# Second projection: a GpSimd copy with columns outermost for the right operand, and left and right operands of adjacent squares in turn

## The chip, the cores and the metric

One core of one Trainium2 chip runs the whole program. The metric is device time in microseconds (us), the median over the runs; lower is better.

## The reference, cut to what matters

The input `x` is 384 x 384 positions of 128 channels. Two layers follow each other; the change touches only the second one:

```
x = x + triangle(groupnorm(x))              # layer 0: two gated operands, mixed over k, layer norm, gate
y = groupnorm(x)                            # layer 1
left  = einsum('ikd,ed->ike', y, Wa) + ba
right = einsum('kjd,ed->kje', y, Wb) + bb
x = x + y + einsum('ikd,kjd->ijd', left, right)
```

So both operands of the last product are projections of the same array `y`. In `left` the summed index k is the column of `y`, in `right` it is the row.

## The kernel before, in words

The program runs in stages that follow one another: weights and statistics (`stats0`), the first projection (`project0`), the first mix (`mix`), the join (`join0`), the second projection (`project1`) and the second mix. Each stage is one block in which every engine has its own instruction stream; semaphores join the streams.

`project1` cuts the 384 x 384 positions into SQUARES = 9 squares of 128 x 128. A square is read from memory in G = 8 groups of IB = 16 rows (`x`, f32, a ring of XR = 4 buffers of 1 MiB). ScalarE scales a quarter of a group (QT = 4 rows, 512 elements a partition) to f16 (`yh`, line 1309) and VectorE computes the rest that f16 lost (`yl`, line 1334; its two tensor inputs `x` and `yh` both lie in SBUF). `yh` and `yl` hold a whole square each and are doubled, so that the next square is split while this one is projected.

TensorE takes `yh` and `yl` as the weights (the stationary operand), one row or column of the square at a time, and the 128 x 128 projection matrices as the moving operand. Every batch is one PSUM bank: one matmul of 512 columns adds the constant part (line 1287), then come four times three matmuls of 128 columns (high times high, high times low, low times high, lines 1294 to 1296). A square has 64 batches: first all 32 batches of the left operand, in which the weights are the rows `yh[k][:, t, :]` (128 adjacent elements), then all 32 of the right operand, in which they are the columns `yh[k][:, :, t]` (128 elements 256 bytes apart). The right batches also write their bank through `spread`: each matmul writes every fourth f32 of it. I call these the left half and the right half of a square.

ScalarE copies every bank to the f16 stage buffer (line 1319), VectorE writes what that copy lost next to it (line 1342), and SyncE stores each full stage buffer of 1 MiB (`store_stage`, line 1366) and loads the next rows of `x` (line 1251). TensorE may begin a batch when VectorE is done with the batch eight before it in the ring of eight banks (`v_lo`). The splits of the next square are laid between the copies: after every second batch one quarter is split on ScalarE and on VectorE. GpSimd has no work in this stage.

The order on each engine is written out by hand in `body(q, k, more)` of each stream, with `squares` looping over the squares. SyncE issues all DMAs of the stage from one queue, in the order of its program: a load after every second store.

Of the kernel before, what the change touches and what calls it, by code (L numbers as in the profile page):

```python
# [29 lines left out]
C = 128  # L30
GROUP = 4
NG = C // GROUP
IB = 16
# [1157 lines left out]
def project1(nc, p):  # L1191
# [6 lines left out]
    G = 128 // IB  # L1198
    with ExitStack() as ctx:
        sb = lambda n, s, d: ctx.enter_context(nc.sbuf_tensor("sq_" + n, s, d))  # L1200
        XR, SR = 4, 4
        x = [sb(f"x{k}", [C, IB, 128], F32) for k in range(XR)]
        yh = [sb(f"yh{k}", [C, 128, 128], F16) for k in range(2)]
        yl = [sb(f"yl{k}", [C, 128, 128], F16) for k in range(2)]
# [4 lines left out]
        x_lo = p.sem("sq_x_lo")  # L1209
        projected = p.sem("sq_projected")  # L1210
# [4 lines left out]
        BATCHES = 2 * G * B  # L1215
# [3 lines left out]
        def squares(engine, body):  # L1219

            body(0, 0, True)
            with engine.Fori(0, (SQUARES - 3) // 2) as i:
                body(2 * i + 1, 1, True)
                body(2 * i + 2, 0, True)
            body(SQUARES - 2, (SQUARES - 2) % 2, True)
            body(SQUARES - 1, (SQUARES - 1) % 2, False)
# [5 lines left out]
        def rows_of(y, g, m):  # L1232
            return y[:, g * IB + m * QT:g * IB + (m + 1) * QT, :]

        def half_of(g, half, m):
            tile = stage[g % SR][:, :, :]
            if g < G:
# [3 lines left out]
        def bank_of(g, n):  # L1241
            if g < G:
                return bank[n % 8][:, :, :].rearrange("p i (h c) -> p i h c", c=CH)
            return spread(n).rearrange("p i (h c) -> p h c i", c=CH)

        with nc.Block() as block:
            @block.sync
            def _(sp):
                def load(q, g):
                    it, kt = q // KT, q % KT  # L1250
                    sp.dma_start(x[g % XR][:, :, :],
                                 p.x1[:, it * 128 + g * IB:it * 128 + (g + 1) * IB, kt * 128:(kt + 1) * 128]
                                 ).then_inc(loaded[g % XR], 16)

                def store(q, g):
                    it, kt = q // KT, q % KT
                    sp.wait_ge(v_lo, q * BATCHES + (g + 1) * B + LO0)
                    parts, rows, blk = (p.b_parts, it, kt * G + (g - G)) if g >= G else (p.a_parts, kt, it * G + g)
                    store_stage(sp, stage[g % SR], parts, rows, blk).then_inc(stored[g % SR], 16)


                for f in range(G + XR - 1):
                    if f >= XR:
                        sp.wait_ge(x_lo, B * (f - XR + 1))
                    load(f // G, f % G)
                for q in range(SQUARES):
                    for g in range(2 * G):
                        f = (q + 1) * G + g // 2 + XR - 1
                        if g % 2 == 0 and f < SQUARES * G:
                            sp.wait_ge(x_lo, B * (f - XR + 1))  # L1270
                            load(f // G, f % G)
                        store(q, g)
# [4 lines left out]
            def _(pe):  # L1277
                def body(q, k, more):
                    for g in range(2 * G):
                        right = g >= G  # L1280
                        wh, wl = (p.lbh, p.lbl) if right else (p.lah, p.lal)
                        if not right:
                            pe.wait_ge(x_lo, q * (G * B) + B * (g + 1))
                        for m in range(B):
                            n = g * B + m
                            pe.wait_ge(v_lo, q * BATCHES + (n + 1))
                            pe.matmul(bank[n % 8][:, :, :].rearrange("p i c -> p (i c)"), lhsT=p.half_ones[:, :],
                                      rhs=p.kap1[:, 2 * int(right), :], start=True, stop=False)
                            for u in range(QT):
                                t = (g % G) * IB + m * QT + u  # L1290
                                hi = yh[k][:, :, t] if right else yh[k][:, t, :]
                                lo = yl[k][:, :, t] if right else yl[k][:, t, :]
                                dst = spread(n)[:, u, :] if right else bank[n % 8][:, u, :]
                                pe.matmul(dst, lhsT=hi, rhs=wh[:, :], start=False, stop=False)
                                pe.matmul(dst, lhsT=hi, rhs=wl[:, :], start=False, stop=False)  # L1295
                                last = pe.matmul(dst, lhsT=lo, rhs=wh[:, :], start=False, stop=(u == QT - 1))  # L1296
                            last.then_inc(projected, 1)
                squares(pe, body)

            @block.scalar  # L1300
            def _(act):
# [3 lines left out]
                def split(q, k, g, m):  # L1305
                    at = slice(m * QT, (m + 1) * QT)
                    if m == 0:
                        act.wait_ge(loaded[g % XR], (q * (G // XR) + (g // XR + 1)) * 16)
                    act.activation(rows_of(yh[k], g, m), x[g % XR][:, at, :], ACT.Copy,  # L1309
                                   scale=p.st1[:, 0:1]).then_inc(x_hi, 1)  # L1310

                def body(q, k, more):
                    for g in range(2 * G):
                        for m in range(B):
                            n = g * B + m
                            if m == 0:
                                act.wait_ge(stored[g % SR], (q * (2 * G // SR) + (g // SR + 1)) * 16)
# [145 lines left out]
```

## Time and profile before

| | us |
|---|---|
| median of 3 runs | 4654.02 (4642.85 to 4663.73) |
| the profiled execution | 4663.98 |
| its span | 4662.2 |
| second projection in it, first load to last store | 3018.1 to about 3903 |

The span is the time from the first to the last instruction in the profile, on the one core. The rows further down come from this one execution. Engines: PE is TensorE, PEld its weight loads, DVE VectorE, ACT ScalarE, POOL GpSimd, SPq the DMA queue of SyncE. In the groups by line, the number behind `x` is the count, the two numbers behind the bar are busy us and the mean ns of one instruction, and behind the second bar stands the idle time just before them and what ended it.

### The profile page before, as it was taken

The page shows a single profiled execution, that of the slowest core. Times are in us where ns is not written, and L with a number is a line of the kernel's source. Part 1 is how long each engine was busy: PE and PEld are TensorE (multiplying, and loading weights), DVE is VectorE, ACT ScalarE, POOL GpSimd, SP SyncE. Part 2 cuts the span into 40 slices and gives each one's busy share as a digit, 9 for nine tenths or more (in the row PEclk, how much of TensorE's full clock was granted, in tenths as well). Part 3 has the DMA queues.
Part 4 walks back from the last instruction along what each step waited for, and adds up shares of the span by engine and source line. Part 5 has one row for each costly group of instructions (what it writes and reads, how often), then busy time and mean ns, then how long its engine had stood idle before and what let it go on. Part 6 is the DMA issues. An engine that isn't in the chain of part 4 may idle for free. (4 is left out here: it accounts for less than half of the span.)

```text
span 4662.2 us, 77329 instructions
## 1 busy us (share of the span) xinstructions
PE 4042.8 (87%) x26789; PEld 2986.0 (64%) x26789; DVE 3058.9 (66%) x4141; ACT 2906.6 (62%) x3737; POOL 1898.5 (41%) x999
## 2 busy tenths in 40 slices
PE   5775999999997999996888888789888997787878
PEld 2443888888886888881222222288877786676766
DVE  6886677777775233337888888799999992222222
ACT  4663777777775555554666767598999883222222
POOL 4653666666664555554777777500000000000000
PEclk9897999999998999995777777799999998898989
DMA  5554688898887999985777777499888887999999
GB/s 202 197 194 180 231 299 296 293 311 307 300 290 241 376 395 394 394 314 210 264 264 267 268 263 277 181 309 269 266 245 245 254 254 280 408 409 408 409 408 351
DMA packets 1104957, 1366.03 MB, mean 293 GB/s; under 512 B 24603, under 2 KB 962901, under 8 KB 1098677
## 3 DMA queue, kind: packets, MB, share of 16 engines
q1 hardware_dynamic: 1104820, 1364.24, 82.5%
q8 instruction: 82, 1.34, 0.1%
q14 instruction: 55, 0.44, 0.0%
HBM read 833.59 MB, written 530.55 MB: 293 GB/s over the span
## 5 line engine op out<-in xcount | busy, mean ns | idle before, releaser
L795 PE MATMUL mix_bank<-mix_pb,mix_pa 128*128 128x384 f16 x2304 | 768.0, 333 | 208.3 <-DMA mix_pa<-a_parts 207.8
L796 PE MATMUL mix_bank<-mix_pb,mix_pa 128*128 128x384 f16 x2304 | 765.9, 332 | 0.0
L797 PE MATMUL mix_bank<-mix_pb,mix_pa 128*128 128x384 f16 x2304 | 765.1, 332 | 0.0
L1342 DVE TENSOR_TENSOR sq_stage<-sqbank,sq_stage 128x512 f16<-128x512 f32 x576 | 669.1, 2657 | 43.8 <-ACT sq_stage L1319 43.1
L626 PE MATMUL zset<-const_rows,pj_rt 128*128 128x256 f16 x2304 | 628.6, 273 | 44.7 <-POOL pj_yl L605 44.7
L1334 DVE SCALAR_TENSOR_TENSOR sq_yl<-sq_x,st,sq_yh 128x512 f16<-128x512 f32 x288 | 623.7, 3145 | 15.3 <-ACT sq_yh L1309 15.2
L629 PE MATMUL zset<-wl,pj_yh 128*128 128x256 f16 x2304 | 628.6, 273 | 0.0
L628 PE MATMUL zset<-wh,pj_yh 128*128 128x256 f16 x2304 | 628.6, 273 | 0.0
L630 PE MATMUL zset<-wh,pj_yl 128*128 128x256 f16 x2304 | 628.5, 273 | 0.0
L1319 ACT ACTIVATE sq_stage<-sqbank 128x512 f16<-128x512 f32 x576 | 543.2, 1165 | 92.1 <-PE sqbank L1296 53.1
L680 DVE SCALAR_TENSOR_TENSOR zset<-zset,pj_sig 128x512 f32<-128x512 f32 x576 | 401.9, 699 | 267.6 <-ACT pj_sig L652 267.6
L884 DVE SCALAR_TENSOR_TENSOR mix_o<-mix_bank,mix_res 128x384 f32<-128x384 f32 x384 | 206.9, 555 | 552.7 <-PE mix_bank L797 404.6
L869 ACT ACTIVATE mix_res<-mix_res,mix_st 128x1152 f32<-128x1152 f32 x128 | 173.0, 1352 | 567.8 <-DMA mix_res<-x 567.6
L795 PEld LDWEIGHTS mix_bank<-mix_pb,mix_pa 128*128 128x128 f16 x2304 | 332.1, 144 | 271.2 <-issue 221.3
L652 ACT ACTIVATE pj_sig<-zset 128x512 f32<-128x512 f32 x576 | 342.8, 597 | 218.6 <-PE zset L630 180.2
L605 POOL TENSOR_TENSOR pj_yl<-x_rows,pj_yh 128x512 f16<-128x512 f32 x288 | 333.2, 1157 | 315.6 <-ACT pj_yh L640 315.6
L839 DVE TENSOR_TENSOR mix_S<-mix_S,mix_o 128x1152 f32<-128x1152 f32 x128 | 173.9, 1358 | 428.3 <-ACT mix_o L812 428.3
L828 POOL TENSOR_TENSOR mix_S<-mix_S,mix_sq 128x1152 f32<-128x1152 f32 x128 | 339.3, 2651 | 265.7 <-ACT mix_sq L816 265.7
L1095 POOL TENSOR_TENSOR join_yl<-join_yn,join_yh 128x1536 f16<-128x1536 f32 x96 | 341.0, 3552 | 261.4 <-ACT join_yh L1060 261.4
L1309 ACT ACTIVATE sq_yh<-sq_x,st 128x512 f16<-128x512 f32 x288 | 398.2, 1465 | 23.9 <-DMA sq_x<-x 23.9
L598 POOL TENSOR_TENSOR x_rows<-x_rows,r_rows 128x512 f32<-128x512 f32 x288 | 366.4, 1273 | 58.5 <-POOLq L221 58.5
L1295 PE MATMUL sqbank<-lbl,sq_yh 128*128 128x128 f16 x1152 | 386.0, 335 | 0.0
(223 smaller groups left out, 10177.1 us busy)
## 6 DMA issues: line engine op xcount, KB each, us to landing
mix_pb<-b_parts SPq DMA_DIRECT2D x128, 1152.0 KB, 11.2
mix_pa<-a_parts SPq DMA_DIRECT2D x128, 1152.0 KB, 12.8
x_rows<-in_x SPq DMA_DIRECT2D x24, 3072.0 KB, 13.9
r_rows<-r_full SPq DMA_DIRECT2D x24, 3072.0 KB, 18.5
a_parts<-pj_stage_a SPq DMA_DIRECT2D x72, 1024.0 KB, 5.0
b_parts<-pj_stage_b SPq DMA_DIRECT2D x72, 1024.0 KB, 8.0
ab_sum<-mix_o SPq DMA_DIRECT2D x128, 576.0 KB, 9.5
join_x<-in_x SPq DMA_DIRECT2D x96, 768.0 KB
```

What stands on the lines that cost most here:

```text
L626: pe.matmul(dst, lhsT=rt[k][:, t0 // QT, kt * 128:(kt + 1) * 128], rhs=p.const_rows[:, u, w], start=True, stop=False)
L628: pe.matmul(dst, lhsT=hi, rhs=p.wh[:, w], start=False, stop=False)
L629: pe.matmul(dst, lhsT=hi, rhs=p.wl[:, w], start=False, stop=False)
L630: last = pe.matmul(dst, lhsT=lo, rhs=p.wh[:, w], start=False, stop=True)
L680: dve.scalar_tensor_tensor(out=value, in0=value, scalar=1.0 / WS, in1=sig[:, n % 4, :, :], op0=ALU.mult, op1=ALU.mult).then_inc(prod_done, 1)
L795: pe.matmul(dst, lhsT=a_hi, rhs=b_hi, start=(kt == 0), stop=False)
L796: pe.matmul(dst, lhsT=a_hi, rhs=b_lo, start=False, stop=False)
L797: last = pe.matmul(dst, lhsT=a_lo, rhs=b_hi, start=False, stop=(kt == KT - 1))
L1309: act.activation(rows_of(yh[k], g, m), x[g % XR][:, at, :], ACT.Copy, scale=p.st1[:, 0:1]).then_inc(x_hi, 1)
L1319: act.activation(half_of(g, 0, m), bank_of(g, n), ACT.Copy).then_inc(v_hi, 1)
L1334: dve.scalar_tensor_tensor(out=rows_of(yl[k], g, m), in0=x[g % XR][:, at, :], scalar=p.st1[:, 0:1], in1=rows_of(yh[k], g, m), op0=ALU.mult ...
L1342: dve.tensor_tensor(half_of(g, 1, m), bank_of(g, n), half_of(g, 0, m), ALU.subtract).then_inc(v_lo, 1)
```

## The change

`project1` is rewritten; the other stages are the same. (In `build` the small tensors that only the earlier stages use are now released before `project1`, which gives it the room.)

- `x`, `yh` and `yl` become rings of four buffers that hold one unit each: UR = 8 rows, 1024 elements a partition. ScalarE and VectorE split a unit with one instruction each, 16 units a square.
- GpSimd copies each unit of `yh` and of `yl` into `yth` and `ytl`, whole squares with the column as the outer index (`"p r j -> p j r"`): it reads elements 256 bytes apart and writes runs of eight elements. That makes 32 copies of 1024 elements a square, 288 in all. The right operand's weights are then `yth[...][:, t, :]`, 128 adjacent elements.
- The right half of square q - 1 is projected in one round with the left half of square q, group by group in turn (`rounds`, `steps`). The first round has only left groups, a tenth round only right ones.
- New waits: ScalarE waits before a split until GpSimd has turned the unit four before it (`turned`); TensorE waits before the first right group of a round until the whole square is turned; GpSimd waits at the start of a round until TensorE has finished the round before.
- SyncE issues two loads of 512 KiB a group in place of one of 1 MiB; the stores are as many and as large as before.

The write pattern of the right operand in PSUM (`spread`) and both stage layouts stay.

```
@@ tensors @@
+        x = [sb(f"x{k}", [C, UR, 128], F32) for k in range(XR)]
+        yh = [sb(f"yh{k}", [C, UR, 128], F16) for k in range(YR)]
+        yl = [sb(f"yl{k}", [C, UR, 128], F16) for k in range(YR)]
+        yth = [sb(f"yth{k}", [C, 128, 128], F16) for k in range(2)]
+        ytl = [sb(f"ytl{k}", [C, 128, 128], F16) for k in range(2)]
@@ order of the rounds @@
+        def rounds(engine, body):
+            body(0, 0, True, False)
+            with engine.Fori(0, (SQUARES - 3) // 2) as i:
+                body(2 * i + 1, 1, True, True)
+                body(2 * i + 2, 0, True, True)
+            body(SQUARES - 2, (SQUARES - 2) % 2, True, True)
+            body(SQUARES - 1, (SQUARES - 1) % 2, True, True)
+            body(SQUARES, SQUARES % 2, False, True)
+        def steps(left, right):
+            return [(g, r) for g in range(G) for r in (False, True) if (right if r else left)]
@@ SyncE @@
+                for q in range(SQUARES + 1):
+                    for s, (g, right) in enumerate(steps(q < SQUARES, q > 0)):
+                        if not right:
+                            for u in (2 * g, 2 * g + 1):
+                                at = q * U + u + XR
+                                if at < SQUARES * U:
+                                    sp.wait_ge(x_lo, q * U + u + 1)
+                                    load(at // U, at % U)
+                        sp.wait_ge(v_lo, first_batch(q) + (s + 1) * B + LO0)
+                        store(q - int(right), s, g, right)
@@ TensorE @@
+                        if r and g == 0:
+                            pe.wait_ge(turned, q * U)
...
-                                hi = yh[k][:, :, t] if right else yh[k][:, t, :]
-                                lo = yl[k][:, :, t] if right else yl[k][:, t, :]
+                                if r:
+                                    t = g * IB + m * QT + v
+                                    hi, lo, dst = yth[1 - k][:, t, :], ytl[1 - k][:, t, :], spread(n)[:, v, :]
+                                else:
+                                    t = (m % 2) * QT + v
+                                    hi, lo, dst = yh[u % YR][:, t, :], yl[u % YR][:, t, :], bank[n % 8][:, v, :]
@@ GpSimd @@
+                def turn(q, k, u):
+                    at = slice(u * UR, (u + 1) * UR)
+                    pool.wait_ge(x_hi, q * U + (u + 1))
+                    pool.sem_inc(turning, 1)
+                    pool.tensor_copy(yth[k][:, :, at], yh[u % YR][:, :, :].rearrange("p r j -> p j r"))
+                    pool.wait_ge(x_lo, q * U + (u + 1))
+                    pool.sem_inc(turning, 1)
+                    pool.tensor_copy(ytl[k][:, :, at], yl[u % YR][:, :, :].rearrange("p r j -> p j r")).then_inc(turned, 1)
+                def body(q, k, left, right):
+                    if left and right:
+                        pool.wait_ge(projected, first_batch(q))
+                    for u in range(U if left else 0):
+                        turn(q, k, u)
@@ ScalarE (VectorE likewise, with wait x_hi and then yl) @@
+                def split(q, u):
+                    act.wait_ge(loaded[u % XR], (q * (U // XR) + (u // XR + 1)) * 16)
+                    if not (isinstance(q, int) and q == 0 and u < YR):
+                        act.wait_ge(turned, q * U + u - (YR - 1))
+                    act.activation(yh[u % YR][:, :, :], x[u % XR][:, :, :], ACT.Copy, scale=p.st1[:, 0:1]).then_inc(x_hi, 1)
...
+                            if left and m == 1 and not (isinstance(q, int) and q == SQUARES - 1 and g == G - 1):
+                                if right:
+                                    split_next(q, g, int(r))
+                                else:
+                                    split_next(q, g, 0)
+                                    split_next(q, g, 1)
```

## Rows read from the trace of the kernel before

**Rows 1.** Stretches around the second projection: busy us (count), clock, DMA share, GB/s.

```profile
3018.00:3027.00 9.00, 0.00 (x0) 0.00 (x0) 2.69 (x4) 3.00 (x5) 0.00 (x0) 0.50 0.92 273
3027.00:3898.00 871.00, 791.66 (x7488) 706.39 (x7488) 818.56 (x860) 774.91 (x860) 0.00 (x0) 0.99 0.86 258
3898.00:3905.00 7.00, 0.00 (x0) 0.00 (x0) 1.14 (x2) 0.62 (x2) 0.00 (x0) 0.70 0.49 150
```

**Rows 2.** Stretches view: inside a left half, then inside a right half.

```profile
3330.00:3350.00 20.00, 20.00 (x297) 17.29 (x294) 20.00 (x34) 17.15 (x32) 0.00 (x0) 1.00 1.04 307
3390.00:3420.00 30.00, 26.00 (x182) 23.10 (x182) 30.00 (x26) 29.73 (x27) 0.00 (x0) 1.00 0.56 168
```

**Rows 3.** By tile sqbank: count, duration ns min/median/max, first and last start.

```profile
L1294 PEld LDWEIGHTS sqbank<-lah,sq_yh x1152: 95/98/152, 3027.1 to 3842.7; 128*128 128x128 f16 x192
L1294 PE MATMUL sqbank<-lah,sq_yh x1152: 217/219/314, 3027.5 to 3842.8; 128*128 128x128 f16 x192
...
L1294 PEld LDWEIGHTS sqbank<-lbh,sq_yh x1152: 202/252/313, 3073.4 to 3897.1; 128*128 128x128 f16 x192
L1294 PE MATMUL sqbank<-lbh,sq_yh x1152: 272/318/379, 3073.6 to 3897.2; 128*128 128x128 f16 x192
...
L1287 PE MATMUL sqbank<-kap,half_ones x576: 376/389/634, 3027.1 to 3895.9; 128*128 128x512 f16 x192
```

**Rows 4.** Groups by line, left half (3330 to 3350 us), TensorE: busy us, mean ns.

```profile
L1287 PE MATMUL sqbank<-kap,half_ones 128*128 128x512 f16 x23 | 8.7, 379 | 0.0
```

**Rows 5.** Same view, right half (3390 to 3420 us), TensorE.

```profile
L1287 PE MATMUL sqbank<-kap,half_ones 128*128 128x512 f16 x14 | 5.5, 391 | 4.0 <-DVE sq_stage L1342 3.6
```

**Rows 6.** Same view, left half, VectorE.

```profile
L1342 DVE TENSOR_TENSOR sq_stage<-sqbank,sq_stage 128x512 f16<-128x512 f32 x23 | 14.8, 680 | 0.6 <-ACT sq_stage L1319 0.6
L1334 DVE SCALAR_TENSOR_TENSOR sq_yl<-sq_x,st,sq_yh 128x512 f16<-128x512 f32 x11 | 8.1, 740 | 0.0
```

**Rows 7.** Same view, right half, VectorE.

```profile
L1334 DVE SCALAR_TENSOR_TENSOR sq_yl<-sq_x,st,sq_yh 128x512 f16<-128x512 f32 x9 | 39.5, 7615 | 0.0
L1342 DVE TENSOR_TENSOR sq_stage<-sqbank,sq_stage 128x512 f16<-128x512 f32 x17 | 38.5, 6481 | 0.0
```

**Rows 8.** Same view, left half, ScalarE.

```profile
L1319 ACT ACTIVATE sq_stage<-sqbank 128x512 f16<-128x512 f32 x21 | 12.1, 600 | 2.9 <-PE sqbank L1296 2.4
```

**Rows 9.** Same view, right half, ScalarE.

```profile
L1319 ACT ACTIVATE sq_stage<-sqbank 128x512 f16<-128x512 f32 x18 | 23.1, 1507 | 0.3 <-PE sqbank L1296 0.2
```

**Rows 10.** Waits view, 3018 to 3905 us: us in total, times, longest.

```profile
PEld sqbank L1287 <- DVE sq_stage L1342: 98.8, 181, 2.9
PE sqbank L1287 <- DVE sq_stage L1342: 75.2, 108, 14.2
```

**Rows 11.** DMA view, 3027 to 3898 us.

```profile
DMA packets 439019, 224.28 MB, mean 258 GB/s; under 512 B 3408, under 2 KB 438925, under 8 KB 438925
```

**Rows 12.** By line L1095, GpSimd's subtraction in the join: ns min/median/max.

```profile
L1095 POOL TENSOR_TENSOR join_zl<-join_zn,join_zh x96: 3085/3099/3121, 2138.4 to 2992.6; 128x1536 f16<-128x1536 f32 x96
```

**Rows 13.** Groups by line, GpSimd, whole run.

```profile
L828 POOL TENSOR_TENSOR mix_S<-mix_S,mix_sq 128x1152 f32<-128x1152 f32 x128 | 339.3, 2651 | 265.7 <-ACT mix_sq L816 265.7
...
L822 POOL MEMSET mix_S<- 128x1152 f32 x1 | 1.1, 1058 | 22.2 <-POOLq L554 22.2
```

**Rows 14.** Timeline, 60 to 90 us, GpSimd: start, us, what.

```profile
61.23 3.75 POOL L272 TENSOR_TENSOR csum<-r_rows 128x1152 f32<-128x1152 f32 x1 [2.68 <-DVE S L413]
65.06 3.61 POOL L274 TENSOR_TENSOR csum<-csum,r_rows 128x1152 f32<-128x1152 f32 x1
```

**Rows 15.** The same stretch, VectorE.

```profile
62.41 3.79 DVE L382 SCALAR_TENSOR_TENSOR scratch<-r_rows 128x1152 f32<-128x1152 f32 x1
```

**Rows 16.** By line L272: the same GpSimd addition, least and longest.

```profile
L272 POOL TENSOR_TENSOR csum<-x_rows x16: 2621/2996/3803, 31.8 to 369.5; 128x1152 f32<-128x1152 f32 x16
```

**Rows 17.** By tile sq_x, queue of the loads: issue duration, then landing.

```profile
L1251 SPq DMA_DIRECT2D sq_x<-x x72: 379/2890/4028, 3018.1 to 3762.8; - x72
...
DMA to landing us min/median/max: 5.4/9.0/11.2
```

More of the change, by code:

```diff
@@ L1209, in project1 @@
         x_lo = p.sem("sq_x_lo")
+        turning = p.sem("sq_turning")
+        turned = p.sem("sq_turned")
         projected = p.sem("sq_projected")
@@ L1256, in store @@
+                def store(q, s, g, right):
                     it, kt = q // KT, q % KT
[L1257 to L1272, printed above, removed]
+                    parts, rows, blk = (p.b_parts, it, kt * G + g) if right else (p.a_parts, kt, it * G + g)
+                    store_stage(sp, stage[s % SR], parts, rows, blk).then_inc(stored[s % SR], 16)
@@ new lines, in _ @@
+                for u in range(XR):
+                    load(0, u)
+                for q in range(SQUARES + 1):
+                    for s, (g, right) in enumerate(steps(q < SQUARES, q > 0)):
+                        if not right:
+                            for u in (2 * g, 2 * g + 1):
[5 more added lines that the diff above has]
+                        store(q - int(right), s, g, right)
@@ L1314, in body, with split_next @@
+                def split_next(q, g, j):
+                    u = 2 * (g + 1) + j
+                    split(q + u // U, u % U)
+                def body(q, k, left, right):
+                    for s, (g, r) in enumerate(steps(left, right)):
                         for m in range(B):
-                            n = g * B + m
+                            n = s * B + m
                             if m == 0:
-                                act.wait_ge(stored[g % SR], (q * (2 * G // SR) + (g // SR + 1)) * 16)
@@ L1318, in body @@
-                            act.wait_ge(projected, q * BATCHES + (n + 1))
-                            act.activation(half_of(g, 0, m), bank_of(g, n), ACT.Copy).then_inc(v_hi, 1)
-                            if more and m % 2:
-                                split(q + 1, 1 - k, g // 2, (g % 2) * 2 + m // 2)
-                for g in range(G):
-                    for m in range(B):
-                        split(0, 0, g, m)
-                squares(act, body)
+                                act.wait_ge(stored[s % SR], (first_group(q) // SR + (s // SR + 1)) * 16)
@@ L1327, in _ @@
+                split(0, 0)
+                split(0, 1)
+                rounds(act, body)
             @block.vector
@@ L1343, in body @@
                                               ALU.subtract).then_inc(v_lo, 1)
-                            if more and m % 2:
-                                split(q + 1, 1 - k, g // 2, (g % 2) * 2 + m // 2)
-                for g in range(G):
-                    for m in range(B):
-                        split(0, 0, g, m)
-                squares(dve, body)
+                            if left and m == 1 and not (isinstance(q, int) and q == SQUARES - 1 and g == G - 1):
+                                if right:
+                                    split_next(q, g, int(r))
+                                else:
+                                    split_next(q, g, 0)
+                                    split_next(q, g, 1)
@@ L1352, in batch_of @@
+                split(0, 0)
+                split(0, 1)
+                rounds(dve, body)
 def batch_of(stage, ab, half, m):
```

159 lines of the change are left out of this document (75 added, 84 removed).

## The prediction

> **What bounds the kernel now.** I read the stretches first: only the second projection changes, and it lasts from the first load at 3018.1 us to about 3903 us, 885 us [rows 1]. What lies before and after it is the same code. Inside it the TensorE clock is at 0.99 of 2.4 GHz, so the clock has nothing to give back. GpSimd is idle.
>
> Next the same view inside one square [rows 2]. In a left half the DMA share is 1.04 at 307 GB/s; in a right half it is 0.56 at 168 GB/s. So the stage changes its bound twice a square. The count of the batches' first matmul gives the pace: 23 in 20 us in the left half [rows 4], 14 in 30 us in the right half [rows 5], that is 0.87 and 2.14 us a batch. 32 batches of each are 27.8 + 68.6 = 96 us a square, and nine squares 868 us: the stage is told by these two numbers. A right batch costs 2.5 left ones.
>
> Why is the right half slow? By tile, a weight load from adjacent elements takes 98 ns, from a column 256 bytes apart 252 ns, and the matmuls behind it 318 against 219 ns [rows 3]. But VectorE and ScalarE are slow too: VectorE ends 34 instructions in 20 us on the left (0.59 us each) [rows 6] and 26 in 30 us on the right (1.15 us each) [rows 7]; ScalarE's copy of a bank takes 600 ns there [rows 8] and 1507 ns here [rows 9]. (In rows 7 the durations of single instructions overlap, so I go by counts.) VectorE's split, which touches no PSUM, is slowed with them. What they share in the right half is the SBUF, out of which TensorE then reads at a pitch. The waits view has TensorE waiting for VectorE's L1342 most: 98.8 and 75.2 us [rows 10]. So: pitched weight loads slow TensorE itself and the two engines that free its banks.
>
> **TensorE after the change.** Left batches stay at 0.87 us. In a right batch the weight loads become like the left ones. The matmuls still write every fourth f32: the least duration of a right matmul is 272 ns against 217 ns on the left [rows 3]. The 512-column matmul with 376 ns at least, and 217 ns for 128 columns, give 159 ns for 384 columns, so 128 columns stream in 53 ns; the 55 ns more mean that a right matmul streams in 108 ns. The 512-column matmul next to the pitched loads is hardly slower (391 against 379 ns [rows 4, 5]), so I put the 55 ns down to the PSUM writes, which stay. A right batch is then 0.21 + 12 x 0.108 = 1.51 us, and a square 27.8 + 48.3 = 76 us: 685 us in nine.
>
> **DMA.** The stage moves 224.28 MB between 3027 and 3898 us [rows 11]. The bytes stay; only the last round (right groups alone, 8.4 MB in 32 x 1.51 = 48 us) leaves the DMAs idle. With the few MB outside these 871 us the stage moves 216 MiB, 226.5 MB, so 218 MB before that round; at the 307 GB/s of the left half they are 710 us, and with 10 us of lead-in and the last 48 the stage is 768 us. That rate is of a stretch of 20 us, so I allow 3% on either side and put the floor at its lower end, 745 us. That is the floor if nothing else binds: 140 us less than now. SyncE issues 32 DMAs a square instead of 24. An issue takes 0.38 to 4.0 us of its queue, long when the DMAs are busy, and a load lands 9.0 us later [rows 17]; the ring holds two groups, two times 9.6 us of TensorE work, so I cost the eight more issues at nothing while loads run two groups ahead. A load now stands ahead of each left store and waits for `x_lo`: if the splits are late, stores and then the stage buffers are late with them.
>
> **ScalarE and VectorE.** At the pace of the left half a bank takes each of them 0.6 us. VectorE has a unit of four banks and one split of 1024 elements: 2.4 + 2 x 0.6 = 3.6 us (two splits of 512 at about 0.6 us a piece), 58 us a square. Both are below TensorE's 76 us, so alone they do not bind. The launches saved by doubling the split I cost at nothing.
>
> **GpSimd.** It gets 32 copies of 1024 f16 elements a square, 288 in all, and it has no such copy in this trace, so the price T of one is bounded from rows. From below: a memset of 1152 elements takes 1058 ns, 0.92 ns an element [rows 13], so T is at least 0.94 us. From above: a subtraction with two inputs takes 3099 ns for 1536 elements, 2.02 ns an element [rows 12]; if on top each pitched element costs what it costs TensorE's weight load, (252 - 98) / 128 = 1.20 ns [rows 3], T is 1024 x 3.22 = 3.3 us. I take the memset's element plus that pitch, 0.92 + 1.20 = 2.12 ns: T = 2.17 us. The two-input rate alone, an access more per element without a pitch, gives 2.07 us, so the value stands between two readings that nearly agree.
>
> The second cost is between GpSimd and VectorE. At 61.23 us a GpSimd addition starts that takes 3.75 us where the same one takes 2.62 at least [rows 14, 16]; the VectorE instruction with two SBUF inputs that started at 62.41 lasted 3.79 us [rows 15], and ended when GpSimd's was over plus its own 1.1; then GpSimd's next takes 3.61. So each waits until the other's instruction is done. A split of 1024 elements therefore costs GpSimd 1.13 x 1024 / 1152 = 1.0 us, and costs VectorE the rest of the copy in flight, on average T / 2 = 1.1 us: 4.7 us a unit for VectorE. For GpSimd a unit is 2T + 1.0 = 5.34 us against TensorE's 76 / 16 = 4.75 us and the DMAs' 4.8. GpSimd becomes the bound, narrowly. Its lateness is passed on: ScalarE stands before a split until the unit four before is turned; behind it in its queue are the copies of the next banks, behind those VectorE's, and TensorE runs out of banks after eight batches. TensorE's wait for the whole square turned falls in the same chain; GpSimd's own wait for the round before costs nothing as long as it is the late one.
>
> Sum: 10 us until the first unit is split, 144 x 5.34 = 769 us of turning, then the last right groups, which have no other work beside them: 48 + 3 us for the last store. That is 830 us against 885: 55 us less. The profiled execution took 4663.98 us in all, so 4609 us by its own time; the median of the runs shown is 10 us lower, hence 4600.
>
> **A rule that speaks against it.** The Trainium skill (SBUF — State Buffer, "Who interferes with whom") says that only the port pair of VectorE and GpSimd is contended and that TensorE and ScalarE wait for nobody. On the first half the trace agrees: rows 14 and 15. On the second it does not: ScalarE is 2.5 times slower in the right half, GpSimd idle [rows 8, 9]. Were the rule right, that slowness would have another cause, which could stay.
>
> **Rivals.**
> A. GpSimd is hidden: T below 1.88 us, where 144 x (2T + 1.0) + 61 meets the floor of 745 us. Then 4664 - 140 = 4524, 4514 by the median. For it: GpSimd would have only one input here. Against: none of its rows with an input is below 2 ns an element.
> B. GpSimd's copy is dear. For it: two of the three ways to put a pitch on a row's price (below, and the upper bound) lie beyond the break-even. Against: both sums that rest on the fewest steps, 2.07 and 2.17 us, lie before it. Break-even is at 144 x (2T + 1.0) + 61 = 885, T = 2.36 us; beyond it every 0.1 us costs 29 us. If the pitch multiplies the element's price as it does for TensorE's load (252 / 98 = 2.57 x 0.92 = 2.36 ns) T is 2.42 us; if it multiplies half of the two-input rate of L828 (2651 ns for 1152, 2.30 ns an element [rows 13]), 1.15 x 2.57 = 2.96 ns, T is 3.0 us. I price B at 2.6 us, nearer the first: 144 x 6.2 + 61 = 954 us, 69 more than now, 4723. With T at its upper bound it is 144 x 7.6 + 61 = 1155 us, 4924. The slower side also holds GpSimd's own pitched reads slowing VectorE and ScalarE, as TensorE's do now.
> The Trainium skill (GPSIMD Engine Reference, "Performance pitfalls for Q7 kernels") has a figure for reads more than 8 bytes apart: about 2.9 instead of 1.9 cycles an element. At its 1.2 GHz an estimate from it is 2.4 ns an element, T near 2.5 us, slower than now by some 35 us; no row here shows such a read.
> C. The slowness of the right batches comes from the spread PSUM writes and stays: 2.14 us a right batch, 868 us and the ends, 4655, no change. For it: the writes of the right half differ too. Against: VectorE's split is slowed, and it has nothing in PSUM.
>
> **Chances.** Forecast (T between 1.88 and 2.36) 0.35, A 0.25, B 0.32, C 0.08. What a measurement here can tell from no change is about 0.5%, 23 us; that is T from 2.28 to 2.44, some 0.04 of the forecast and 0.02 of B. With C: within 0.5% 0.14, faster 0.56, slower 0.30. The forecast's own range is 4515 to 4655. The range that should hold 8 of 10 goes from the floor, 4500, to T = 2.8 us (144 x 6.6 + 61 = 1011 us, 126 more), 4780.
>
> **What would show it.** The mean of the GpSimd copies: 2.17 us, longer by up to 1.1 where a split falls in; GpSimd busy over 90% of the stage until 50 us before its end. Right weight loads at 98 ns, right matmuls at 272 ns, ScalarE's bank copy at 600 ns throughout. If the copies are below 1.9 us and the DMA share is 1.0, A holds. If ScalarE stays at 1500 ns with contiguous weights, C does. The forecast is wrong if TensorE's wait is not for a chain that starts at GpSimd.

## The result, and the profile after

The changed kernel takes 4582.06 us (median of 4 runs, 4579.24 to 4587.71) against 4653.74 us before in the same session. The ratio is 0.9848, with a 95% interval from 0.9824 to 0.9872: 1.5% faster, 72 us. The forecast was 4600 us.

The profiled execution has a span of 4585.9 us. The second projection runs in it from 3021.2 us (first load) to 3817.9 us (first load of the next stage): 797 us, against 886 us from 3018.1 to 3904.2 us before. The rest of the program took 3789 us against 3776, so the stage gained 89 us and the rest gave 13 back.

Ten of the 13 us lie in the second mix, whose code is the same in both kernels. The stretch from its first load to the end, before and then after:

```profile
3904.20:4662.20 758.00, 598.75 (x3456) 499.18 (x3456) 206.93 (x384) 174.87 (x136) 0.00 (x0) 0.90 1.03 399
3817.90:4585.90 768.00, 597.42 (x3456) 498.74 (x3456) 206.40 (x384) 174.88 (x136) 0.00 (x0) 0.89 1.02 393
```

The engines do the same work in it, and the DMAs move 393 instead of 399 GB/s. It is no scatter of one run: in the three traces with the kernel before's `project1` (before, e4, e5) the stretch is 758 us long, in all eleven traces with the changed one 767 to 769 us. What slows it was not found. The changed `build` also gives the tiles other places in SBUF, and no run separates that from the rest.

The stretches view of the kernel after: the whole stage, then a stretch of its first round (left groups only), of an inner round, and of the last round (right groups only). The columns are those of [rows 1].

```profile
3021.20:3817.90 796.70, 724.90 (x7488) 644.74 (x7488) 627.19 (x720) 471.29 (x720) 685.26 (x288) 0.95 1.01 286
3030.00:3100.00 70.00, 42.00 (x430) 33.42 (x429) 52.48 (x48) 35.23 (x50) 70.00 (x29) 0.79 0.86 225
3300.00:3350.00 50.00, 50.00 (x538) 45.13 (x537) 40.33 (x51) 33.38 (x53) 44.02 (x20) 1.00 1.07 308
3760.00:3810.00 50.00, 50.00 (x429) 46.09 (x427) 22.58 (x33) 19.62 (x33) 0.00 (x0) 1.00 0.66 188
```

In the whole stage the DMA share went from 0.86 to 1.01 [rows 1]. The three kinds of round look different. In the first, GpSimd is busy 70 of 70 us. In an inner round TensorE is busy throughout, GpSimd 44 of 50 us, and the DMA share is 1.07: all three stand side by side. In the last only TensorE is full. These are readings of busy time; which of the three holds an inner round is what the experiments ask.

The tile views give the durations of single instructions, minimum, median and maximum in ns, to be set beside [rows 3] and [rows 7 to 9]:

```profile
L1313 PEld LDWEIGHTS sqbank<-lbh,sq_yth x1152: 97/139/233, 3106.3 to 3810.3; 128*128 128x128 f16 x192
L1313 PE MATMUL sqbank<-lbh,sq_yth x1152: 272/314/502, 3106.7 to 3810.4; 128*128 128x128 f16 x192
...
L1326 POOL COPY sq_yth<-sq_yh x144: 1914/2980/3024, 3026.6 to 3752.9; 128x1024 f16<-128x1024 f16 x144
```

```profile
L1329 POOL COPY sq_ytl<-sq_yl x144: 1897/1967/3011, 3029.5 to 3755.8; 128x1024 f16<-128x1024 f16 x144
```

```profile
L1304 PE MATMUL sqbank<-kap,half_ones x576: 379/421/715, 3027.8 to 3809.2; 128*128 128x512 f16 x192
L1361 ACT ACTIVATE sq_stage<-sqbank x576: 573/597/625, 3029.8 to 3811.0; 128x512 f16<-128x512 f32 x192
L1390 DVE TENSOR_TENSOR sq_stage<-sqbank,sq_stage x576: 673/678/693, 3030.5 to 3811.6; 128x512 f16<-128x512 f32 x192
```

The median right weight load is 139 ns instead of 252, least 97; the prediction had 98 (e3 shows where the rest comes from). The right matmul keeps its least duration of 272 ns. ScalarE's bank copy is between 573 and 625 ns in all 576 cases, and VectorE's between 673 and 693; before, VectorE's had a median of 2008 ns. A GpSimd copy takes 1.90 us at least, and many of the high ones take 2.98.

That second value is the meeting with VectorE. The timeline of an inner stretch, GpSimd and then VectorE's split (start, duration):

```profile
3300.34 2.98 POOL L1326 COPY sq_yth<-sq_yh 128x1024 f16<-128x1024 f16 x1
3303.27 1.97 POOL L1329 COPY sq_ytl<-sq_yl 128x1024 f16<-128x1024 f16 x1
3305.19 2.97 POOL L1326 COPY sq_yth<-sq_yh 128x1024 f16<-128x1024 f16 x1
```

```profile
3304.97 1.35 DVE L1378 SCALAR_TENSOR_TENSOR sq_yl<-sq_x,st,sq_yh 128x1024 f16<-128x1024 f32 x1 [0.35 <-ACT sq_yh L1348]
```

The split starts at 3304.97, before the copy that starts at 3305.19, and lasts 1.35 us; the copy takes 2.97 us instead of 1.91. A unit costs GpSimd 4.84 us (the mean of six units from 3300.34 us on; the one shown takes 4.85), 1.0 us of it for this.

The waits view of the stage (us in total, times, longest):

```profile
ACT sq_stage L1361 <- PE sqbank L1315: 204.8, 304, 6.3
ACT sq_yh L1348 <- DMA sq_x<-x: 102.9, 48, 18.1
...
PE sqbank L1304 <- DVE sq_yl L1378: 54.8, 31, 7.7
PEld sqbank L1304 <- DVE sq_yl L1378: 46.3, 23, 8.5
POOL sq_yth L1326 <- PE sqbank L1315: 31.7, 7, 5.4
...
ACT sq_yh L1348 <- POOL sq_ytl L1329: 22.9, 9, 3.9
...
PEld sqbank L1304 <- DVE sq_stage L1390: 3.2, 1, 3.2
```

ScalarE now waits for TensorE's banks (it has room), and for the loads of `x`. TensorE's waits for VectorE's bank work, 98.8 and 75.2 us before [rows 10], are down to 3.2 us. In their place it waits for VectorE's splits, 54.8 and 46.3 us, and 63.4 us of these 101 lie between 3028 and 3106 us, in the first round. There ScalarE's whole wait for GpSimd (22.9 us) falls too: the chain from GpSimd over the splits to TensorE, which the prediction describes, runs in the first round.

### The profile page after: what moved, and what is told of

It reads as the page before. It is cut to its first block and busy times, and to the rows that moved or that the text cites. A ratio compares the mean times of both kernels' runs of the same rounds, so it can differ in the third digit from the quotient of the medians.

```text
span 4585.9 us, 77938 instructions
## 1 busy us (share of the span) xinstructions
PE 3976.4 (87%) x26789; PEld 2926.7 (64%) x26789; DVE 2865.3 (62%) x3997; ACT 2598.4 (57%) x3593; POOL 2583.9 (56%) x1287
## 5 line engine op out<-in xcount | busy, mean ns | idle before, releaser
L795 PEld LDWEIGHTS mix_bank<-mix_pb,mix_pa 128*128 128x128 f16 x2304 | 332.0, 144 | 282.8 <-issue 231.7
L1095 POOL TENSOR_TENSOR join_yl<-join_yn,join_yh 128x1536 f16<-128x1536 f32 x96 | 342.0, 3563 | 259.7 <-ACT join_yh L1060 259.7
L1361 ACT ACTIVATE sq_stage<-sqbank 128x512 f16<-128x512 f32 x576 | 328.6, 595 | 207.1 <-PE sqbank L1315 204.8
L1326 POOL COPY sq_yth<-sq_yh 128x1024 f16<-128x1024 f16 x144 | 388.1, 2695 | 62.3 <-PE sqbank L1315 31.7
L1390 DVE TENSOR_TENSOR sq_stage<-sqbank,sq_stage 128x512 f16<-128x512 f32 x576 | 366.8, 680 | 70.5 <-ACT sq_stage L1361 68.9
L797 PEld LDWEIGHTS mix_bank<-mix_pb,mix_pa 128*128 128x128 f16 x2304 | 332.5, 144 | 54.6 <-issue 9.1
L796 PEld LDWEIGHTS mix_bank<-mix_pb,mix_pa 128*128 128x128 f16 x2304 | 332.3, 144 | 52.4 <-issue 10.1
```

What stands on the lines that cost most here:

```text
L795: pe.matmul(dst, lhsT=a_hi, rhs=b_hi, start=(kt == 0), stop=False)
L796: pe.matmul(dst, lhsT=a_hi, rhs=b_lo, start=False, stop=False)
L797: last = pe.matmul(dst, lhsT=a_lo, rhs=b_hi, start=False, stop=(kt == KT - 1))
L1326: pool.tensor_copy(yth[k][:, :, at], yh[u % YR][:, :, :].rearrange("p r j -> p j r"))
L1390: dve.tensor_tensor(half_of(s, r, 1, m), bank_of(n, r), half_of(s, r, 0, m), ALU.subtract).then_inc(v_lo, 1)
```

## The experiments

All ratios are to the kernel before, run in the same session on the same chip; its medians in the three sessions were 4644.71, 4653.81 and 4643.43 us, so ratios are compared across sessions, not times. The intervals of e1, e2, e3, e9, e10 and e11 overlap that of the change (0.9824 to 0.9872), so the total shows none of them to be faster than it. What tells them apart are the stage lengths and the stretches below, each from one profiled execution. The stage length is taken as above, from the first load to the first load of the next stage (797 us after the change). The view under most experiments is the stretch from 3290 to 3600 us, some four inner squares. For the kernel after it is:

```profile
3290.00:3600.00 310.00, 300.79 (x3175) 269.43 (x3174) 249.61 (x306) 198.90 (x305) 284.26 (x121) 0.98 1.06 306
```

**e1: one GpSimd copy a unit.**

```
-  pool.tensor_copy(ytl[k][:, :, at], yl[u % YR]...).then_inc(turned, 1)
+  # the high copy alone, issued here: pool.tensor_copy(yth[k][:, :, at], yh[u % YR]...).then_inc(turned, 1)
-  hi, lo, dst = yth[1 - k][:, t, :], ytl[1 - k][:, t, :], ...
+  hi, lo, dst = yth[1 - k][:, t, :], yth[1 - k][:, t, :], ...
```

> The kernel after the change, without GpSimd's copy of the low part (TensorE reads the high copy for both, so the right operand's low term is wrong). A unit then costs GpSimd about 1.9 + 1.0 = 2.9 us instead of 4.84. GpSimd theory: the chain through its 288 copies sets the whole stage; the first round (left groups only, 78 us now) shrinks to about 45, the waits at the round's ends vanish, the stage falls from 796 to 745 us or less, 4530 us in all. Theory that three bounds stand side by side (TensorE 76 us a square, DMA share 1.06): the same at the ends, but an inner round stays at 77 us. Theory that GpSimd only follows: no change, 4575 to 4590.

Measured: 4564.19 us, ratio 0.9851 (0.9805 to 0.9897), a stage of 781 us.

```profile
3290.00:3600.00 310.00, 293.88 (x3130) 261.55 (x3128) 221.14 (x301) 187.23 (x301) 118.65 (x61) 1.00 1.06 306
```

GpSimd is busy 119 of 310 us, and the inner rounds move the same 306 GB/s. TensorE's first right matmul comes 61 us after its first matmul instead of 79. So GpSimd sets the first round and not the inner ones; the 16 us that the stage gained are the first round's. That round did not fall to the 45 us expected: from 3030 to 3075 us the DMA share is 1.06 (0.86 in the first round after the change), so with the copies halved the DMAs hold it as well.

**e2: a quarter of the right stores.**

```
+  dst = parts[0:NCH // 4, ...]; sp.dma_start(dst, stage[s % SR][:, 0:NCH // 4, :])   # right groups
```

> The kernel after the change, storing only a quarter of each right group (the rest of b_parts keeps older values): 54 of the stage's 216 MiB less. If the DMAs set the pace of the inner rounds, a square goes from 25.2 to 18.9 MB and the stage gets shorter by up to 8 x 17 us until TensorE's or GpSimd's 77 us a square holds it: less than 15 us in any case if those stand beside it. GpSimd theory: no change, 4570 to 4590, DMA share down to about 0.8. DMA theory: 4560 or less.

Measured: 4548.4 us, ratio 0.9823 (0.9777 to 0.9869), a stage of 768 us, 29 less.

```profile
3290.00:3600.00 310.00, 305.42 (x3285) 274.91 (x3284) 266.92 (x315) 205.51 (x316) 295.01 (x125) 0.99 0.87 240
```

With the DMA share at 0.87, TensorE is busy 305 of 310 us and GpSimd 295. The pace of the inner rounds (3285 matmuls in the stretch against 3175) rose by 3.5%, and then TensorE and GpSimd stopped it. Neither of the two theories in its pure form, and 29 us is more than the 15 that were expected at most if TensorE and GpSimd stood beside the DMAs: the DMAs held the inner rounds, by a small margin.

**e3: the right operand's matmuls write adjacent f32.**

```
-  hi, lo, dst = yth[1 - k][:, t, :], ytl[1 - k][:, t, :], spread(n)[:, v, :]
+  hi, lo, dst = yth[1 - k][:, t, :], ytl[1 - k][:, t, :], bank[n % 8][:, v, :]
```

> The kernel after the change, with the right matmuls writing 128 adjacent f32 of the bank instead of every fourth (the columns of the right operand then come out in the wrong order). If the 55 ns more of a right matmul are the spread PSUM writes, its least duration falls from 272 to 217 ns and a right batch from 1.51 to 0.89 us. TensorE theory: the stage gets shorter by several per cent. GpSimd theory: an inner round stays at 77 us, only the last round (right groups alone, 53 us) shrinks, by about 15 to 20 us (then bound by VectorE, ScalarE and the stores): 4560 to 4570.

Measured: 4558.05 us, ratio 0.9846 (0.9799 to 0.9894), a stage of 774 us. By tile, then the stretch:

```profile
L1313 PEld LDWEIGHTS sqbank<-lbh,sq_yth x1152: 97/98/152, 3096.8 to 3774.3; 128*128 128x128 f16 x192
L1313 PE MATMUL sqbank<-lbh,sq_yth x1152: 219/219/314, 3097.2 to 3774.3; 128*128 128x128 f16 x192
```

```profile
3290.00:3600.00 310.00, 232.01 (x3151) 194.57 (x3149) 256.69 (x300) 184.13 (x299) 288.50 (x121) 0.96 1.06 305
```

The right matmul falls from 314 to 219 ns (least 272 to 219), so the 55 ns of the prediction were the spread writes. The right weight load's median falls from 139 to 98 ns with it: the 139 ns came with the spread writes too, not with a pitch. TensorE's busy time in the stretch falls from 301 to 232 us, and the pace does not move (3151 matmuls). The stage's 22 us are from the last round, where TensorE alone was the bound: it goes from 53 to 32 us.

**e4: the kernel before, right weights read along the rows.**

```
-  hi = yh[k][:, :, t] if right else yh[k][:, t, :]
+  hi = yh[k][:, t, :]          # lo likewise
```

> The kernel before, where the right half reads its weights along the rows as the left half does (so the right operand is wrong); halves, spread PSUM writes and everything else stay, GpSimd does nothing. Theory that the pitched weight loads slow ScalarE and VectorE: ScalarE's bank copy is 600 ns in the right half too, a right batch takes 1.5 instead of 2.14 us, and the stage falls from 885 to 720 to 770 us: 4490 to 4540 in all. Theory that the spread PSUM writes do: the bank copy stays at about 1500 ns, and the time at about 4650.

Measured: 4514.38 us, ratio 0.9746 (0.9700 to 0.9793), a stage of 735 us. The stretch, and ScalarE's bank copy between 3300 and 3600 us, first before and then in this run:

```profile
3290.00:3600.00 310.00, 307.68 (x3315) 277.35 (x3313) 247.16 (x383) 219.66 (x383) 0.00 (x0) 1.00 1.08 322
```

```profile
L1319 ACT ACTIVATE sq_stage<-sqbank 128x512 f16<-128x512 f32 x196 | 180.8, 1059 | 28.9 <-DMA a_parts<-sq_stage 13.4 <-PE sqbank L1296 13.3
```

```profile
L1319 ACT ACTIVATE sq_stage<-sqbank 128x512 f16<-128x512 f32 x244 | 142.8, 599 | 90.0 <-PE sqbank L1296 70.1 <-DMA a_parts<-sq_stage 16.7
L1309 ACT ACTIVATE sq_yh<-sq_x,st 128x512 f16<-128x512 f32 x122 | 87.8, 719 | 0.0
```

ScalarE's copy has a mean of 599 ns over left and right halves together, against 1059 in the same stretch before (1507 in a right half, [rows 9]). VectorE's bank work has a median of 683 ns over the stage, against 2008 before. Nothing but the weights' pitch was changed, so the pitch slowed ScalarE and VectorE. The old order needs no evening out of the DMA load by hand: at 322 GB/s it is full as well.

**e5: the kernel before, pitched weights, adjacent PSUM writes.**

```
-  dst = spread(n)[:, u, :] if right else bank[n % 8][:, u, :]
+  dst = bank[n % 8][:, u, :]
```

> The kernel before with its pitched weight loads, but the right matmuls write 128 adjacent f32 of the bank (the right operand's columns come out in the wrong order). The other half of e4. If the pitched loads alone slow ScalarE and VectorE, the bank copy stays at about 1500 ns in the right half, a right batch near 2.1 us, and the time within 20 us of before. If the spread PSUM writes took part, the right half gets faster: 4600 or less.

Measured: 4644.14 us, ratio 0.9990 (0.9957 to 1.0024): no change. ScalarE between 3300 and 3600 us, both halves together:

```profile
L1319 ACT ACTIVATE sq_stage<-sqbank 128x512 f16<-128x512 f32 x200 | 198.1, 1277 | 18.7 <-DMA a_parts<-sq_stage 10.1 <-PE sqbank L1296 4.5 <-issue 1.8
L1309 ACT ACTIVATE sq_yh<-sq_x,st 128x512 f16<-128x512 f32 x101 | 162.7, 1668 | 0.0
```

1277 ns a bank copy and 1668 ns a split, where e4 has 599 and 719; VectorE's bank work has a mean of 1879 ns against 685. (How many right halves lie in the stretch differs a little from run to run, so 1277 is not to be set against the 1059 of before.) With e4 this settles rival C: the slowness came from the weight loads and not from the PSUM writes.

**e6: the order of the change, weights still pitched.** GpSimd copies without turning.

```
-  pool.tensor_copy(yth[k][:, :, at], yh[u % YR][:, :, :].rearrange("p r j -> p j r"))
+  pool.tensor_copy(yth[k][:, at, :], yh[u % YR][:, :, :])      # ytl likewise
-  hi, lo, dst = yth[1 - k][:, t, :], ytl[1 - k][:, t, :], spread(n)[:, v, :]
+  hi, lo, dst = yth[1 - k][:, :, t], ytl[1 - k][:, :, t], spread(n)[:, v, :]
```

> The kernel after the change in order, rings and waits, but GpSimd copies without turning (adjacent reads and writes) and TensorE reads the right weights at a pitch from that copy, as before. It shows the order alone. Theory that the gain is from the weight loads: right batches are slow again at about 2.1 us and ScalarE's and VectorE's work of the left groups, now next to them, is slowed too; the DMAs can fill the gaps, but the sum stays with TensorE: 8 x 96 + first and last round, 4640 to 4720, no gain. Theory that spreading the DMA load evenly over the time is what pays: 4600 or less. GpSimd's contiguous copy: 1.0 us (memset's rate) to 1.9 (no price for the pitch).

Measured: 4665.87 us, ratio 1.0026 (0.9999 to 1.0052), a stage of 876 us. The stretch, and the copy by tile:

```profile
3290.00:3600.00 310.00, 280.87 (x2743) 258.36 (x2743) 299.18 (x266) 264.84 (x266) 177.82 (x108) 0.99 0.97 267
```

```profile
L1326 POOL COPY sq_yth<-sq_yh x144: 1030/1536/6657, 3030.1 to 3828.3; 128x1024 f16<-128x1024 f16 x144
```

The order alone gives nothing in the total: the stage is 10 us shorter than before, and the second mix behind it 10 us longer. The copy of adjacent elements takes 1.03 us at least, and up to 6.66 us. Two things lengthen it. One is VectorE's split, as after the change: in the first round, where no weight is read at a pitch, a copy beside a split takes up to 2.05 us and one without 1.03 to 1.04. The other is the pitch. Of the copies (high and low, by the timelines of the whole stage) that no split overlaps, 124 ran beside no pitched weight load and took 1.03 to 1.16 us, and 19 ran beside such loads for over 80% of their time and took 1.44 to 3.22, 2.77 in the median. So GpSimd is slowed by TensorE's pitched reads like the others.

**e7: GpSimd writes at the pitch instead of reading at it.**

```
-  yth[k][:, :, at], yh[u % YR][:, :, :].rearrange("p r j -> p j r")
+  yth[k][:, :, at].rearrange("p j r -> p r j"), yh[u % YR][:, :, :]
```

> The kernel after the change, GpSimd's copy with the loops the other way round: it reads 128 adjacent elements and writes them 256 bytes apart. Same output. If the 1.92 us of a copy is the price of the pitched reads, it falls to 1.0 to 1.4 us, GpSimd drops out, the first round shrinks from 78 to about 50, and the rest stays with the DMAs: 4550 to 4565. If the price is per element whatever the pattern, or a pitched write costs as much, nothing moves: 4575 to 4590.

Measured: 5234.34 us, ratio 1.1260 (1.1207 to 1.1313), a stage of 1449 us. Both expectations missed.

```profile
L1326 POOL COPY sq_yth<-sq_yh x144: 4959/4972/5744, 3029.5 to 4405.4; 128x1024 f16<-128x1024 f16 x144
```

The same 1024 elements take 4.96 us, 2.6 times the pitched read. A unit costs GpSimd 9.6 us (four units between 3300.51 and 3338.96 us), and the whole stage follows it: 144 x 9.6 = 1382 us of turning.

**e8: the right group first in every step.**

```
-  return [(g, r) for g in range(G) for r in (False, True) if (right if r else left)]
+  return [(g, r) for g in range(G) for r in (True, False) if (right if r else left)]
-  pool.wait_ge(projected, first_batch(q))
+  pool.wait_ge(projected, first_batch(q) - B)
-  split_next(q, g, int(r))
+  split_next(q, g, int(not r))
```

> The kernel after the change with the right group ahead of the left one in every step, and GpSimd's wait at the start of a round shortened by the last left group (four batches, 3.6 us). GpSimd idles 31.7 us in the seven largest of these waits. If they count, up to 25 us less, 4560. If the DMAs at a share of 1.06 hold the inner rounds, GpSimd's waits are slack and nothing changes, 4575 to 4590; it can lose a few us where TensorE now waits sooner for the turned square.

Measured: 4683.88 us, ratio 1.0076 (1.0050 to 1.0102), a stage of 898 us: 101 us longer than after the change, which neither expectation had. The waits view has one large entry (102.9 us after the change):

```profile
ACT sq_yh L1348 <- DMA sq_x<-x: 368.6, 67, 18.2
```

In SyncE's program the loads stand ahead of the left group's store. With the right group first they came one store later, behind a wait for that group's last bank.

**e9: e8 with the loads ahead of the right group's store.**

```
-  if not right:
+  if right or q == 0:           # the two loads of the group, ahead of this store
```

> e8 with one thing put back: SyncE issues the two loads of a group ahead of the first store of the step (now the right group's), as in the kernel after the change, and not behind it. If e8 lost its 100 us because the loads stood one store later in SyncE's queue (ScalarE waited 368.6 us for them against 102.9), the time returns to that of the change or a few us below, 4565 to 4590. If it was the order of the groups on TensorE, it stays near 4680.

Measured: 4582.69 us, ratio 0.9881 (0.9825 to 0.9936), a stage of 795 us. So the place of the loads in SyncE's queue cost the 101 us, and the order of the groups costs nothing. GpSimd's shorter wait gave nothing either.

```profile
ACT sq_yh L1348 <- DMA sq_x<-x: 227.4, 63, 18.3
```

ScalarE still waits 227.4 us for the loads, and it costs nothing any more: this wait is the DMAs being full, told by another name.

**e10: every load as early as its buffer is free.**

```
+  ...                           # ahead of the rounds: units 4 and 5 of square 0, each behind its wait
+  for j in ((0, 1) if q == 0 else ((1,) if right else (0,))):
+      at = q * U + 2 * (g + 1) + j + XR
+      if q < SQUARES and at < SQUARES * U:
+          sp.wait_ge(x_lo, at - XR + 1)
+          load(at // U, at % U)
```

> The kernel after the change, each load issued as soon as its buffer is free: unit u + 4 ahead of the store of the group in which unit u is split, about one group earlier. ScalarE's 102.9 us of waiting for loads should go to under 30. Theory that the DMAs are full in the inner rounds (306 GB/s, share 1.06): the bytes do not move faster, 4570 to 4585, gain below 10 us. Theory that late loads cost time as in e8: 20 to 40 us less, 4545 to 4560.

Measured: 4571.54 us (6 runs), ratio 0.9869 (0.9827 to 0.9911), a stage of 791 us. Its interval covers nearly all of that of the change, so no gain is shown. The waits view:

```profile
ACT sq_stage L1363 <- DMA b_parts<-sq_stage: 70.9, 38, 3.1
ACT sq_stage L1363 <- DMA a_parts<-sq_stage: 62.9, 37, 3.3
...
ACT sq_yh L1350 <- DMA sq_x<-x: 0.9, 1, 0.9
```

The wait for loads is gone (0.9 us), and 133.8 us of waiting for the stores have come in its place. That fits loads issued earlier standing in front of stores in the same full queues.

**e11: e1 and e3 together.** GpSimd makes only the high copy, TensorE reads it for both parts, and the right matmuls write adjacent f32.

> e1 and e3 together: GpSimd makes one copy a unit and the right matmuls write adjacent f32 (the right operand wrong in both ways). GpSimd then needs 47 us a square, TensorE 56, VectorE 58, only the DMAs keep their 25.2 MB. If they are the bound of the inner rounds, a square stays at 80 to 82 us and only first and last round get shorter: 4530 to 4545. If not, a square falls towards 60 us, the stage by over 100: 4450.

Measured: 4551.22 us, ratio 0.9828 (0.9773 to 0.9884), a stage of 767 us.

```profile
3290.00:3600.00 310.00, 224.65 (x3074) 185.83 (x3071) 215.09 (x296) 183.95 (x298) 117.18 (x59) 0.98 1.05 302
```

TensorE is busy 225 of 310 us, GpSimd 117, VectorE 215, ScalarE 184, and the inner rounds are no faster (3074 matmuls against 3175), at 302 GB/s and a share of 1.05. The time was expected at 4530 to 4545 in this case; the first round, 61 us as in e1, did not shrink further. This is the clearest of the runs: in the inner rounds the DMAs alone are enough to set the pace.

**e12: one load of 1 MiB a group.** `x` as two buffers of 16 rows, one `dma_start` for both units at the old place.

> The kernel after the change, loading a group of 16 rows in one DMA of 1 MiB instead of two of 512 KiB, issued at the same place. The packets are the same 512 bytes. If the number of DMAs costs the full queue something (e4 with 1 MiB loads moved 322 GB/s against 306), 10 to 20 us less; if not, 4575 to 4590, or some us more because the first unit waits for the whole MiB.

Measured: 4590.15 us, ratio 0.9903 (0.9874 to 0.9932), a stage of 796 us. No gain; the number of DMAs is not what keeps the rate at 306 GB/s.

## Why the prediction was right, and where it was not

**The cause.** That pitched weight loads slow TensorE and also ScalarE and VectorE was right: e4 shows that without the pitch both are fast, e5 that without the spread writes both stay slow. That it goes through the SBUF is argued and not shown; for it speaks that ScalarE's split, which touches no PSUM, is slowed too (1668 ns in e5 against 719 in e4). The Trainium skill (SBUF — State Buffer, "Who interferes with whom") says that TensorE and ScalarE wait for nobody. The measurement decides against that sentence for ScalarE: its bank copy has a mean of 1059 ns before and 599 ns in e4, which differs from it in the pitch of TensorE's weights alone, with GpSimd idle in both. On the pair of VectorE and GpSimd the rule holds, 2.97 against 1.91 us.

**TensorE.** The term of 76 us a square held. In the inner stretch from 3300 to 3350 us it began 42 banks, 1.19 us each, and 64 of them are 76 us. The spread writes were named rightly (e3: 272 to 219 ns at least).

**GpSimd's copy** was the mis-sized term: 2.17 us, measured 1.90 to 1.92. Built from rows that do not show a pitched read, it was 0.92 + 1.20 ns an element; measured are 1.01 ns adjacent to adjacent (e6, 1.03 us) and 1.86 with pitched reads and writes in runs of eight, so the two together cost GpSimd 0.85 ns an element, not the 1.20 that the pitch costs TensorE's load. The 1.0 us a unit for meeting the split was right. A unit is 4.84 us and not 5.34, 144 of them 697 us and not 769. The Trainium skill (GPSIMD Engine Reference, "Performance pitfalls for Q7 kernels") gives about 2.9 instead of 1.9 cycles for reads over 8 bytes apart; by the trace, at its 1.2 GHz, they are 2.2 against 1.2: the extra cycle agrees, the base does not, and rival B, which the rule spoke for, fell with it.

**The bound.** "GpSimd becomes the bound, narrowly" is the step that failed. It holds in the first round only: e1 leaves the inner rounds as they are, e11 leaves them with all engines below three quarters. There the DMAs set the pace, at 306 GB/s instead of the 317 behind the floor of 745 us: 25.2 MB a square are 82 us, just above GpSimd's 77 and TensorE's 76. The prediction set GpSimd's 5.34 us a unit against "the DMAs' 4.8", and that figure was wrong by its own numbers. It spreads 218 MB over all 144 units, but the first round has no right stores, 16.8 MB instead of 25.2. A unit of an inner round is 1.57 MB, 5.1 us at the 307 GB/s of the left half and 5.0 even at 317. Both lie above the 4.84 us that a unit costs GpSimd, so only the copy's price, put too high, made GpSimd the bound there. So the stage adds up as 85 us until the first right group (GpSimd), 8 inner rounds of 81.4 us (651 us, DMAs), 53 us of last right groups (TensorE) and 7 us of last store: 796. Rival A had the DMAs as the bound, but with GpSimd hidden everywhere and 4524 us; the first round is its largest miss, the rate the next. Its condition, a copy below 1.88 us, was missed by 0.02 to 0.04 us.

**The sum.** The stage was forecast at 830 us and came out at 797; 72 us of the difference are the copies, 34 were given back at the ends of the rounds and to the DMAs (144 units took 731 us from first to last copy, not 697); the last 5 us are in the two ends. The rest of the program, put at nothing as the same code, took 13 us more, 10 of them in the second mix; that brought the total nearer to the forecast than its terms are. So the total is in part luck. With the measured unit the prediction's own sum is 10 + 697 + 51 = 758 us, 39 below the stage that was measured: the copy priced too high stood in for the DMAs that it left out.

**What SyncE's queue costs** was put at nothing "while loads run two groups ahead". For the change that held, but with one store between (e8) the same queue costs 101 us. The warning stood in the text, without a price.

**Where the gain went that e4 shows.** Contiguous weights for nothing are worth 151 us of stage (886 to 735, e4), the change gets 89. Of the 62 between them, most lies in the ends that the copy and the order bring: a first round of 79 us paced by GpSimd and a last one of 53 us without DMA loads, 132 us for one square, where an inner one takes 81: 51 of the 62. The inner rounds lose a little too, 306 against 322 GB/s. What makes that difference in rate was not found: it is not the size of the loads (e12) nor their place (e10). No run kept the order of halves with the new tile places, or the new order with the old ones.

## What to carry to other kernels

A strided weight load is not only slower itself: look at the durations of the other engines' instructions in the same stretch before putting their waits down to them. When such a load is moved to an idle engine, price its copy as reads at a pitch and not as writes at one (1.90 against 4.96 us here). Add up the DMA bytes round by round and not over the stage. Where several resources end up side by side, take each away in turn, since none of their waits tells which one binds. In a single queue of DMAs, a load behind a store inherits that store's wait.

## What the runs showed of the hardware that was not expected

- GpSimd copying 1024 f16 elements a partition: 1.03 us adjacent to adjacent, 1.90 us reading 256 bytes apart and writing runs of eight, 4.96 us reading adjacent and writing 256 bytes apart.
- TensorE's pitched weight loads slow GpSimd as well: with no split of VectorE in flight, the adjacent copy takes 1.03 to 1.16 us without them and 1.44 to 3.22 us beside them (e6).
- A matmul of 128 columns that writes every fourth f32 of a PSUM bank takes 53 to 55 ns more than one that writes adjacent ones (272 against 219 ns at least). ScalarE and VectorE are not slowed beside such writes: 573 to 625 and 673 to 693 ns a bank in all cases after the change.
- The second mix, the same code on the same bytes, moved 399 GB/s behind the kernel before's `project1` and 393 to 394 GB/s behind the changed one (758 against 767 to 769 us, every trace).
- From 3290 to 3600 us the DMAs moved 302 to 308 GB/s at a share of 1.05 to 1.08 in the interleaved order whatever was changed (kernel after, e1, e3, e9 to e12), and 322 GB/s at 1.08 in the order of halves (e4).
